# Scan kernel on one Trainium2 core: the residual rows and the gather of GpSimd moved, and ScalarE's first half of a softplus moved forward

## The chip, the cores and the metric

The kernel runs on 1 core of a Trainium2 chip. The metric is device microseconds (us) of one execution. Engines are named as in the trace: PE is TensorE, DVE is VectorE, ACT is ScalarE, POOL is GpSimd, SP is SyncE (it only issues DMAs here). Each engine works through its own list of instructions in order and waits on semaphores that others raise.

## The reference

32 sequences of 512 tokens go through an embedding, a bidirectional Mamba layer and a layer with attention and a mixture of experts. Only the first half matters here:

```
h  = take(W.T, x)                                  # 256 numbers for each token
xn = layernorm(h)
for direction in (forward, backward):              # 512 inner channels
    u, z = split(xn @ Win.T)
    uc   = silu(causal_conv4(u) + convb)
    dt   = softplus(x_dbl[:16] @ Wdt.T + bdt);  x_dbl = uc @ Wx.T  -> also B, C
    h_t  = exp(dt * A) * h_(t-1) + (dt * uc) * B_t        # scan over the 512 tokens
    y    = (sum_n C_t h_t + uc * Dp) * silu(z);  out_dir = layernorm(y @ Wout.T)
h  = h + concat(out_f, out_b) @ Wfuse.T + bfuse
```

The attention and expert layers follow from the stored rows of h and are not touched.

## The kernel before

`mamba_stage` works on one sequence at a time, in two *slots*: d = 0 is the slot in which the forward direction is scanned (t = 2s), d = 1 that of the backward one (t = 2s + 1). Two slots make a *pair*; 32 pairs make the stage. The first is written out, the other 31 are one hardware loop on every engine. While slot t is scanned on DVE, the next slot's projections, convolution and softplus are made ready, so every engine runs one slot ahead of the scan. The order on each engine is written out by hand in a function `slots` for each.

DVE in a slot: `conv` (L793, 12 instructions, from PSUM), in d = 0 then `ln_stats(s + 1)` (L769 and L773, mean and variance of the next sequence's embedding rows in tile `g`), `dead_part` (L857, L861), the `scan` (L848), `bc_product` (L801, L802), `outputs` (L866), in d = 0 `xt_low` (L780), `sums` (L904), `gate` (L913), `dead_test` (L810, L812), `softplus` in two halves (each L833, then L836), `dead_mask` (L816 to L819) and `softplus_end` (L841), which writes the step sizes `v` and raises `dt_ok`. The next slot's `conv` follows directly.

`ln_stats(s + 1)` begins with a wait that all four parts of the gather of sequence s + 1 have landed:

```
dve.wait_ge(S["gath"], 16 * TT * (s + 1))      # ln_stats(s): the four gathers of sequence s
```

POOL in d = 0: `ln_scale` (L288 to L293, four small operations on the statistics), `add_rows` (L318, a DMA that adds a finished block to the stored rows), `row_scale` (L300), `scan_inputs` (L325 and L329, four times: v times uc, and that times B). In d = 1 there is no `ln_scale`, and between `row_scale` and `scan_inputs` stand `keep_residual(s + 1)` (L307, embedding rows plus a bias into `h0c`, which SP stores) and `gather(s + 2)` (L277, a copy of the row numbers, and four indirect DMAs L280 into `g`). Sequence s + 2 is the one whose statistics DVE takes in d = 0 of the next pair. `keep_residual` reads `g`, so the gather that overwrites `g` can't go ahead of it. The wait ahead of `keep_residual` in d = 1 is on `gt_ok`, which DVE's `dead_test` raises; `scan_inputs` waits for `dt_ok`.

ACT in a slot: `front` (L420, L415, L426, in d = 0 also `ln_apply`, L391, which needs `ln_scale`), two copies of the first half (`v_copy`, L436 and L440 for each tile), `softplus_exp` of the first half (L449), in d = 0 `xt_copy` (L397), the two copies of the second half, then the sums (L457), exponential (L449), `row_var` (L383, for POOL's `row_scale`) and logarithms (L463) of both halves, `finish` (L486, which needs `row_scale`), the last convolution tap (L407), `project_copies` (L476, L477) and `decays` (L468). DVE's L833 of a half needs that half's sum and logarithm.

PE in a slot: the z projection and `x_dbl` (L608, L617), `dt_proj` (L625), `row_squares` (L667), in d = 0 `turn_x` (L593, transposes of the normalised rows), `dead_sums` (L632), the u projection of the next slot (L608, 24 matmuls, which in d = 0 need `xt_low`), `dead_count`, `state_sum`, `out_proj` (L656, which needs `finish`) and `fusion` (L677).

Of the kernel before, what the change touches and what calls it, by code (L numbers as in the profile page):

```python
# [55 lines left out]
def mamba_stage(nc, tok_ids, table, w, h1_dram):  # L56
# [6 lines left out]
    with ctx:  # L63
# [83 lines left out]
        S = {n: sem("m_" + n) for n in names}  # L147
# [104 lines left out]
        def _(pool):  # L252
# [18 lines left out]
            def gather(s):  # L271

                if not (isinstance(s, int) and s == 0):
                    pool.wait_ge(S["gath"], 16 * TT * s)
                    pool.wait_ge(S["xn_ok"], TT * s)
                    pool.wait_ge(S["h0_ok"], s)
                pool.tensor_copy(idc[:], ids[:, bass.ds(s * TT, TT)]).then_inc(S["idc_ok"], 1)  # L277
                wait_apart(pool, S["idc_ok"], s + 1)
                for j in range(TT):
                    pool.indirect_dma_start(out=g[:, j, :], out_offset=None, in_=table,  # L280
                                            in_offset=bass.IndirectOffsetOnAxis(ap=idc[:, j:j + 1].bitcast(U32), axis=0)
                                            ).then_inc(S["gath"], 16)
# [19 lines left out]
            def keep_residual(s):  # L302
                if not (isinstance(s, int) and s < 2):
                    pool.wait_ge(S["h1_st"], 16 * (s - 1))
                pool.wait_ge(S["prep_v"], 3 * DIRS + 2)
                pool.wait_ge(S["gath"], 16 * TT * (s + 1))
                pool.tensor_tensor(h0c[:, bass.ds(s % 2, 1)].squeeze(1), g[:],  # L307
                                   cvec[:].unsqueeze(1).to_broadcast([P, TT, DM]), ALU.add).then_inc(S["h0_ok"], 1)
# [11 lines left out]
            def scan_inputs(t, d):  # L320

                pool.wait_ge(S["bcast"], 16 * (t + 1))
                for m in range(MD):
                    pool.wait_ge(S["dt_ok"], t + 1)
                    pool.tensor_tensor(wk[:, m, :], v[:, m, :], uc[d][:, m, :], ALU.mult).then_inc(S["dtu_ok"], 1)  # L325
                    pool.wait_ge(S["dtu_ok"], MD * t + m + 1)
                    if not (isinstance(t, int) and t == 0):
                        pool.wait_ge(S["yz_ok"], NP * (t - 1) + m // 2 + 1)
                    pool.tensor_tensor(tp[:, m, :], wk[:, m, :], bb[d][:, 0, :], ALU.mult).then_inc(S["tp_ok"], 1)  # L329
# [7 lines left out]
            def slots(s, first):  # L337
                for d in range(DIRS):
                    t = 2 * s + d
                    if d == 0:  # L340
                        ln_scale(s + 1)
                    if not first:
                        add_rows(t - 2, d, s - 1)
                    if not (first and d == 0):
                        row_scale(t - 1)
                    if d == 1:
                        pool.wait_ge(S["gt_ok"], 2 * t + 4)
                        keep_residual(s + 1)
                        gather(s + 2)
                    scan_inputs(t + 1, 1 - d)  # L350

            slots(0, True)
            with pool.Fori(1, NSEQ) as s:
                slots(s, False)
# [8 lines left out]
        def _(act):  # L363
# [30 lines left out]
            def xt_copy(s):  # L394
                for k in range(KD):
                    act.wait_ge(S["xt_ps"], KD * s + k + 1)
                    act.activation(xt[0][:, k, :], pj[k][:], ACT.Copy).then_inc(S["xt_ok"], 1)  # L397
# [53 lines left out]
            def softplus_sum(t, halves=range(NP)):  # L451
                for h in halves:
                    mm = slice(2 * h, 2 * h + 2)
                    act.wait_ge(S["y_ok"], NP * t + h + 1)
                    if not (isinstance(t, int) and t == 0):
                        act.wait_ge(S["tp_ok"], MD * (t - 1) + 2 * h + 2)
                    act.activation(wk[:, mm, :], y[:, mm, :], ACT.Identity, bias=1.0).then_inc(S["w_ok"], 1)  # L457
# [85 lines left out]
            def slots(s, first):  # L543
                for d in range(DIRS):
                    t = 2 * s + d
                    front(t + 1, 1 - d, s + 1 if d == 0 else None)
                    more_states(t, d)
                    v_copy(t + 1, 1 - d, range(2))
                    softplus_exp(t + 1, (0,))
                    if d == 0:  # L550
                        xt_copy(s + 1)
                    v_copy(t + 1, 1 - d, range(2, MD))
                    softplus_sum(t + 1, (0,))
                    softplus_exp(t + 1, (1,))
                    if not (first and d == 0):
                        row_var(t - 1)
                    softplus_log(t + 1, (0,))
                    softplus_sum(t + 1, (1,))
                    softplus_log(t + 1, (1,))
                    if not (first and d == 0):  # L560
                        finish(t - 1, 1 - d)
                    back(t + 1, 1 - d, True)
# [1682 lines left out]
```

## Time and profile before

| | us |
|---|---|
| median of 3 runs | 4475.14 (4474.38 to 4475.82) |
| the profiled execution | 4467.49 |
| its span, first to last instruction | 4465.5 |
| scan stage without its ends, 118 to 2490 | 2372.00 |
| busy in it: DVE / PE / ACT / POOL | 2260.95 / 2209.07 / 1799.45 / 1208.97 |

A row of a timeline gives the start, the time that the instructions took, the engine, the line, and what was written from what; in brackets stands how long the engine sat idle before it, and who ended that. Successive instructions of one engine overlap by a little, so the spacing of starts tells the rate. A POOL row with DMA_INDIRECT is the time in which POOL makes up and issues the transfer, not the transfer's own.

### The profile page before, as it was taken

The numbers are of one execution on the slowest core, as the hardware profiler recorded it, in microseconds if no ns is written. First come the engines' busy times: TensorE is split into PE (matmuls) and PEld (weight loads), VectorE is DVE, ScalarE is ACT, GpSimd is POOL, SyncE is SP. The second block draws the span as 40 slices with busy tenths as digits, with TensorE's granted clock in tenths as the row PEclk, the third lists the DMA queues.
The fourth block names the chain that finished last, engine by engine and source line by source line (L and its number), as shares of the span: only waits on it lengthen the run. The fifth ranks groups of instructions, "written<-read, shape, count | busy, mean of one in ns | idle before, by whom it ended". The sixth has DMA issues, their size and how long they took to land. (4 is left out here: it accounts for less than half of the span.)

```text
span 4465.5 us, 69815 instructions
## 1 busy us (share of the span) xinstructions
PE 3979.4 (89%) x19212; PEld 2980.1 (67%) x19213; DVE 3739.2 (84%) x6988; ACT 2838.9 (64%) x4714; POOL 2380.1 (53%) x1989
## 2 busy tenths in 40 slices
PE   6999999999999999999999599999998199989998
PEld 4666666666566666666666377777777189878987
DVE  7999999999999999999999488888887266666666
ACT  5777777777777777777777466665665044444444
POOL 3445555454545454555455456666666455565565
PEclk8989888989989898889898798998898599999999
DMA  2212222222221222222222212222221355555555
GB/s 67 47 41 49 43 46 45 41 50 41 50 41 44 43 46 40 50 41 50 41 48 43 50 55 75 76 76 74 76 76 65 105 85 89 90 93 88 88 90 82
DMA packets 197949, 272.58 MB, mean 61 GB/s; under 512 B 23377, under 2 KB 142546, under 8 KB 197842
## 3 DMA queue, kind: packets, MB, share of 16 engines
q0 software_dynamic: 94720, 131.65, 16.9%
q1 hardware_dynamic: 99680, 137.43, 10.9%
q10 hardware_dynamic: 3442, 2.21, 0.2%
q8 instruction: 50, 0.82, 0.1%
q14 instruction: 57, 0.47, 0.0%
HBM read 121.07 MB, written 150.14 MB: 61 GB/s over the span
## 5 line engine op out<-in xcount | busy, mean ns | idle before, releaser
L608 PE MATMUL pj<-xt,win 128*128 128x512 f32 x3144 | 919.1, 451 | 13.5 <-DVE uc L793 10.4
L608 PEld LDWEIGHTS pj<-xt,win 128*128 128x128 f32 x3144 | 674.6, 217 | 200.4 <-issue 46.8
L2002 POOL DMA_INDIRECT out<-e_y,e_to x272 | 455.7, 1675 | 373.6 <-ACT e_y L2095 307.5
L300 POOL TENSOR_TENSOR r<-r,neg_half 128x4 f32<-128x4 f32 x64 | 91.0, 1422 | 842.4 <-ACT r L383 842.4
L793 DVE SCALAR_TENSOR_TENSOR uc<-pj,convw,uc 128x511 f32<-128x511 f32 (+2 forms) x780 | 516.8, 728 | 5.1 <-ACT uc L407 5.1
L656 PE MATMUL po<-yz,wout 128*128 128x512 f32 x1024 | 483.6, 628 | 28.0 <-ACT fb L486 28.0
L325 POOL TENSOR_TENSOR wk<-v,uc 128x512 f32<-128x512 f32 x260 | 333.0, 1281 | 246.4 <-DVE v L841 245.6
L2052 PE MATMUL e_p<-e_w,e_a 128*128 128x256 f32 x3264 | 419.8, 287 | 48.3 <-DVE e_a L2150 48.3
L2052 PEld LDWEIGHTS e_p<-e_w,e_a 128*128 128x128 f32 x3264 | 397.5, 194 | 58.8 <-DVE e_a L2150 51.5
L656 PEld LDWEIGHTS po<-yz,wout 128*128 128x128 f32 x1024 | 198.7, 199 | 310.2 <-issue 308.2
L2040 PE MATMUL e_p<-e_xt,e_w 128*128 128x512 f32 x1632 | 387.8, 394 | 6.0 <-DVE e_xt L2142 6.0
L2148 DVE CAST e_a<-e_af 128x512 fp32r<-128x512 f32 x272 | 165.7, 609 | 264.2 <-ACT e_af L2088 255.6
L329 POOL TENSOR_TENSOR tp<-wk,bb 128x512 f32<-128x512 f32 x260 | 332.9, 1281 | 30.5 <-POOL wk L325 19.9
L2040 PEld LDWEIGHTS e_p<-e_xt,e_w 128*128 128x128 f32 x1632 | 303.3, 189 | 68.8 <-issue 6.4
L677 PE MATMUL po<-wfus,fo 128*128 128x256 f32 x1024 | 238.1, 386 | 75.3 <-ACT fo L477 75.3
L1216 POOL DMA_INDIRECT expert_in<-a_xs,a_idx x256 | 249.1, 973 | 97.0 <-issue 79.7
L2095 ACT ACTIVATE e_y<-e_p,e_share 128x256 f32<-128x256 f32 x272 | 114.2, 471 | 292.6 <-PE e_p L2052 292.6
L848 DVE TENSOR_TENSOR_SCAN tp<-y,tp 128x512 f32<-128x512 f32 x256 | 291.7, 1198 | 0.0
L833 DVE SCALAR_TENSOR_TENSOR wk<-wk,lg 128x1024 f32<-128x1024 f32 x130 | 231.7, 1782 | 70.8 <-ACT lg L463 70.8
L677 PEld LDWEIGHTS po<-wfus,fo 128*128 128x128 f32 x1024 | 189.3, 190 | 151.4 <-ACT fo L477 128.3
L2088 ACT ACTIVATE e_af<-e_p 128x512 f32<-128x512 f32 x272 | 162.7, 598 | 198.1 <-PE e_p L2040 196.9
L415 ACT ACTIVATE zs<-pj 128x512 f32<-128x512 f32 x260 | 155.5, 598 | 168.9 <-PE pj L608 168.9
(246 smaller groups left out, 9173.9 us busy)
## 6 DMA issues: line engine op xcount, KB each, us to landing
e_x<-expert_in SPq DMA_DIRECT2D x138, 260.0 KB, 2.6
bb<-bc SPq DMA_DIRECT2D x65, 512.0 KB, 5.1
h_rows<-fb POOLq DMA_DIRECT2D x64, 512.0 KB, 6.4
h_rows<-h0c SPq DMA_DIRECT2D x32, 512.0 KB, 2.9
a_h<-h_rows SPq DMA_DIRECT2D x128, 128.0 KB
out<-a_bs SPq DMA_DIRECT2D x128, 128.0 KB
bc<-xd SPq DMA_DIRECT2D x65, 128.0 KB, 2.2
e_w1s<-in_moe_w POOLq DMA_DIRECT2D x10, 512.0 KB
```

The costliest lines, as they stand in the source:

```text
L325: pool.tensor_tensor(wk[:, m, :], v[:, m, :], uc[d][:, m, :], ALU.mult).then_inc(S["dtu_ok"], 1)
L329: pool.tensor_tensor(tp[:, m, :], wk[:, m, :], bb[d][:, 0, :], ALU.mult).then_inc(S["tp_ok"], 1)
L608: i = mm(pj[m][:], win[d][wp][:, k, c:c + P], xt[xp][:, k, :], start=(k == 0 and n == 0), stop=(k == KD - 1 and n == 2))
L656: i = mm(po[k][:], wout[d][:, m, k * P:(k + 1) * P], yz[:, m, :], start=(m == 0), stop=(m == MD - 1))
L677: i = mm(po[h][:, jj * DM:(jj + 1) * DM], fo[:, k, j * P:(j + 1) * P], wfus[d][:, k, :], start=(k == 0), stop=(k == KD - 1))
L793: stt(uc[d][:, m, to], pj[m][:, of], convw[d][:, m, tap:tap + 1], uc[d][:, m, to], ALU.mult, ALU.add).then_inc(S["cv"], 1)
L833: stt(wk[:, mm, :], wk[:, mm, :], 1.0, lg[:, mm, :], ALU.subtract, ALU.subtract).then_inc(S["g_ok"], 1)
L848: nc.vector.tensor_tensor_scan(tp[:, m, step], y[:, m, step], tp[:, m, step], 0.0, ALU.mult, ALU.add).then_inc(S["h_ok"], 1)
L1216: pool.indirect_dma_start(out=xd_dram, out_offset=bass.IndirectOffsetOnAxis(ap=idx[:, k, j:j + 1].bitcast(U32), axis=0), in_=xs[p][:, j, : ...
L2002: pool.indirect_dma_start(out=out, out_offset=bass.IndirectOffsetOnAxis(ap=to[n][:, j:j + 1].bitcast(U32), axis=0), in_=y[n][:, j, :], in_ ...
L2040: o = mm(p1[m][:], w1[i][wp][:, k, m * P:(m + 1) * P], xt[xp][:, k, :], start=(k == 0 and s == 0), stop=(k == KD - 1 and s == 2))
L2052: o = mm(p2[n][:, j, :], a[ap][:, m, (n * HT + j) * P:(n * HT + j + 1) * P], w2[i][wp][:, m, :], start=(m == 0 and s == 0), stop=(m == MF ...
```

## The change

POOL, slot d = 1: `keep_residual` now waits for `dt_ok` in place of `gt_ok`, the same semaphore and value that `scan_inputs` waits for behind it; and the gather stands behind `scan_inputs`. ACT: the sum of the first half stands ahead of the second half's copies in both slots, in d = 1 its logarithm too; the sum of the second half stands ahead of `row_var`.

```diff
@@ GpSimd, slots
                     if d == 1:
-                        pool.wait_ge(S["gt_ok"], 2 * t + 4)
+                        pool.wait_ge(S["dt_ok"], t + 2)
                         keep_residual(s + 1)
+                    scan_inputs(t + 1, 1 - d)
+                    if d == 1:
                         gather(s + 2)
-                    scan_inputs(t + 1, 1 - d)
@@ ScalarE, slots
                     softplus_exp(t + 1, (0,))
                     if d == 0:
                         xt_copy(s + 1)
+                    softplus_sum(t + 1, (0,))
+                    if d == 1:
+                        softplus_log(t + 1, (0,))
                     v_copy(t + 1, 1 - d, range(2, MD))
-                    softplus_sum(t + 1, (0,))
+                    if d == 0:
+                        softplus_log(t + 1, (0,))
                     softplus_exp(t + 1, (1,))
+                    softplus_sum(t + 1, (1,))
                     if not (first and d == 0):
                         row_var(t - 1)
-                    softplus_log(t + 1, (0,))
-                    softplus_sum(t + 1, (1,))
                     softplus_log(t + 1, (1,))
```

Of POOL's list, slot d = 1 of the first pair (the loop has the same order); `h0c` are the residual rows, `g` the gathered rows. Before:

```order
L300 TENSOR_TENSOR r3<-r2,neg_half 128x4
L307 TENSOR_TENSOR h0c<-g,cvec 128x1024
L277 COPY idc<-ids 128x4
L280 DMA g<-in_table,idc 128x256 x4
L325 TENSOR_TENSOR wk<-v,uc0 128x512
L329 TENSOR_TENSOR tp<-wk,bb0 128x512
```

In the changed kernel the same place reads:

```order
L300 TENSOR_TENSOR r3<-r2,neg_half 128x4
L307 TENSOR_TENSOR h0c<-g,cvec 128x1024
L325 TENSOR_TENSOR wk<-v,uc0 128x512
L329 TENSOR_TENSOR tp<-wk,bb0 128x512
L325 TENSOR_TENSOR wk<-v,uc0 128x512
L329 TENSOR_TENSOR tp<-wk,bb0 128x512
L325 TENSOR_TENSOR wk<-v,uc0 128x512
L329 TENSOR_TENSOR tp<-wk,bb0 128x512
L325 TENSOR_TENSOR wk<-v,uc0 128x512
L329 TENSOR_TENSOR tp<-wk,bb0 128x512
L277 COPY idc<-ids 128x4
L280 DMA g<-in_table,idc 128x256 x4
```

The copy of the row numbers and the four gathers moved from ahead of the eight products to behind the last of them.

Of ACT's list, slot d = 1 of the first pair, from the first half's exponential on; `y` is the exponential, `wk` the sum, `lg` the logarithm, `r2` the row variance. Before:

```order
L449 ACTIVATE y<-lg 128x1024
L436 ACTIVATE v<-pj2,bdt0 128x512
L440 ACTIVATE lg<-pj2,bdt0 128x512
L436 ACTIVATE v<-pj3,bdt0 128x512
L440 ACTIVATE lg<-pj3,bdt0 128x512
L457 ACTIVATE wk<-y 128x1024
L449 ACTIVATE y<-lg 128x1024
L383 ACTIVATE r2<-pss,eps 128x4
L463 ACTIVATE lg<-wk 128x1024
L457 ACTIVATE wk<-y 128x1024
L463 ACTIVATE lg<-wk 128x1024
```

In the changed kernel, whose lines stand one further down:

```order
L450 ACTIVATE y<-lg 128x1024
L458 ACTIVATE wk<-y 128x1024
L464 ACTIVATE lg<-wk 128x1024
L437 ACTIVATE v<-pj2,bdt0 128x512
L441 ACTIVATE lg<-pj2,bdt0 128x512
L437 ACTIVATE v<-pj3,bdt0 128x512
L441 ACTIVATE lg<-pj3,bdt0 128x512
L450 ACTIVATE y<-lg 128x1024
L458 ACTIVATE wk<-y 128x1024
L384 ACTIVATE r2<-pss,eps 128x4
L464 ACTIVATE lg<-wk 128x1024
```

The first half's sum and logarithm moved ahead of four copies and an exponential; the second logarithm is the last of the eleven in both lists.

## Rows read from the trace of the kernel before

**Rows 1.** Busy time by engine, windows view, the scan's steady stretch; last, clock and DMA.

```profile
118.00:2490.00 2372.00, 2209.07 (x8008) 1462.96 (x8007) 2260.95 (x2741) 1799.45 (x2815) 1208.97 (x933) 0.90 0.22 45
```

**Rows 2.** Groups of instructions, DVE, the same stretch: busy, mean ns, idle, releaser.

```profile
L833 DVE SCALAR_TENSOR_TENSOR wk<-wk,lg 128x1024 f32<-128x1024 f32 x125 | 225.6, 1805 | 70.4 <-ACT lg L463 70.4
```

**Rows 3.** Timeline of DVE, end of a slot d = 1, begin of d = 0.

```profile
1421.83 3.50 DVE L833 SCALAR_TENSOR_TENSOR wk<-wk,lg 128x1024 f32<-128x1024 f32 x1 [2.00 <-ACT lg L463]
...
1426.51 1.22 DVE L833 SCALAR_TENSOR_TENSOR wk<-wk,lg 128x1024 f32<-128x1024 f32 x1
...
1431.42 7.95 DVE L793 SCALAR_TENSOR_TENSOR uc<-pj,convw,uc 128x511 f32<-128x511 f32 x12
1439.30 1.39 DVE L769 BATCH_NORM_STATS2 stats<-g 128x6 f32<-128x256 f32 x4
```

**Rows 4.** Timeline of POOL, the same place.

```profile
1421.88 2.37 POOL L307 TENSOR_TENSOR h0c<-g,cvec 128x1024 f32 x1
...
1426.20 1.39 POOL L280 DMA_INDIRECT g<-in_table,idc  x1 [0.83 <-POOL idc L277]
...
1430.16 2.15 POOL L280 DMA_INDIRECT g<-in_table,idc  x1 [0.30 <-issue]
1432.62 0.95 POOL L280 DMA_INDIRECT g<-in_table,idc  x1 [0.30 <-issue]
1433.59 1.28 POOL L325 TENSOR_TENSOR wk<-v,uc 128x512 f32<-128x512 f32 x1
...
1442.92 1.27 POOL L329 TENSOR_TENSOR tp<-wk,bb 128x512 f32<-128x512 f32 x1
```

**Rows 5.** Timeline of POOL, the second gather, ahead of the first pair.

```profile
50.29 0.30 POOL L277 COPY idc<-ids 128x4 int32<-128x4 int32 x1 [0.16 <-POOL h0c L307]
51.38 1.08 POOL L280 DMA_INDIRECT g<-in_table,idc  x1 [0.79 <-POOL idc L277]
...
55.27 0.95 POOL L280 DMA_INDIRECT g<-in_table,idc  x1 [0.30 <-issue]
```

**Rows 6.** Windows of half a us behind the gather: last, DMA share and GB/s.

```profile
1434.50:1435.00 0.50, 0.00 (x0) 0.00 (x0) 0.50 (x2) 0.50 (x2) 0.37 (x1) 1.00 0.38 148
1435.00:1435.50 0.50, 0.16 (x1) 0.16 (x2) 0.50 (x2) 0.50 (x2) 0.47 (x1) 1.00 0.00 0
```

**Rows 7.** Timeline of ACT, softplus of that slot d = 1.

```profile
1416.33 0.67 ACT L436 ACTIVATE v<-pj,bdt 128x512 f32<-128x512 f32 x1
...
1418.60 1.07 ACT L457 ACTIVATE wk<-y 128x1024 f32<-128x1024 f32 x1
...
1420.64 1.08 ACT L463 ACTIVATE lg<-wk 128x1024 f32<-128x1024 f32 x1
...
1422.70 1.06 ACT L463 ACTIVATE lg<-wk 128x1024 f32<-128x1024 f32 x1
```

**Rows 8.** Timeline of all engines, slot d = 0 behind it: statistics to projection.

```profile
1444.28 0.52 POOL L288 TENSOR_SCALAR r<-mv 128x4 f32<-128x4 f32 x1
...
1448.53 2.06 ACT L391 ACTIVATE xn<-g,shift,rstd 128x256 f32<-128x256 f32 x4
...
1455.93 1.29 DVE L780 TENSOR_TENSOR xt<-pj,xt 128x512 fp32r<-128x512 f32 x2 [0.97 <-ACT xt L397]
...
1457.27 7.24 PE L608 MATMUL pj<-xt,win 128*128 128x512 f32 x24
```

**Rows 9.** Timeline of PE, first pair, behind idle time.

```profile
69.71 5.25 PE L608 MATMUL pj<-xt,win 128*128 128x512 f32 x12 [10.40 <-DVE uc L793]
...
90.57 7.82 PE L608 MATMUL pj<-xt,win 128*128 128x512 f32 x24 [0.16 <-DVE xt L780]
```

**Rows 10.** Window inside the first of these; third last, the granted clock.

```profile
72.00:73.00 1.00, 1.00 (x4) 0.81 (x3) 1.00 (x3) 0.35 (x1) 0.92 (x2) 0.50 0.00 0
```

**Rows 11.** Timeline of DVE and POOL, the end of the last slot.

```profile
2493.13 2.27 DVE L841 SCALAR_TENSOR_TENSOR v<-v,wk 128x2048 f32<-128x2048 f32 x1
...
2507.92 1.43 POOL L318 DMA_DIRECT2D h_rows<-fb  x1
```

## The prediction

> **What bounds the kernel now.** I read the windows view over the scan's steady stretch first: DVE is busy 2260.95 of 2372.00 us, PE 2209.07, ACT and POOL far less [rows 1]. DVE sets the pace there, and PE follows closely. Then the groups of DVE: of the 111 us in which it is idle, 70.4 stand before the softplus's L833, waiting for ACT's logarithm [rows 2]. Then the timelines of DVE and POOL over one pair of slots. In d = 1 DVE waits 2.00 us for that logarithm, and its first L833 then lasts 3.50 us where the second lasts 1.22; for just that time POOL runs `keep_residual` beside it (1421.88 to 1424.25) [rows 3, 4]. These are the two things that the change takes away, about 4.3 us of a pair.
>
> The same two timelines show what the change puts at risk. POOL's four gathers are issued from 1426.20 to 1433.57, and DVE asks for the gathered rows at 1439.30, right behind a convolution that began at 1431.42 [rows 3, 4]. No idle time stands before L769, so the gather is in time now, but by less than 6 us: it is the gather of this very pair that DVE asks for, not an older one.
>
> **The change part by part.** All times are from the begin of a convolution in d = 0, which starts as `v` is done; POOL is released by the same event, some 0.2 us later (its hand-overs in the rows cost 0.16 to 0.30).
>
> *The gather behind the products.* DVE reaches L769 after 1439.30 - 1431.42 = 7.88 us [rows 3]. POOL now does, from the same event: 0.2 us of hand-over; `keep_residual`, 2.37; the eight products, which take 1442.92 + 1.27 - 1433.59 = 10.60 [rows 4]; and then the gather. The gather's price has two ends. In the loop of before it takes from the end of L307 at 1424.25 to 1433.59, 9.34 us [rows 4]. Ahead of the first pair the same work, from the end of L307 (0.16 before the copy's 50.29) to 55.27 + 0.95, takes 6.09 [rows 5]. I take 6.09: in the loop only the parts beside DVE's softplus are stretched (2.15 for the third), while the fourth, wholly beside the convolution, takes 0.95 like those ahead of the loop [rows 3 to 5], and in the new place DVE has nothing to do. The last transfer of before was issued by 1433.57, and the DMA engines still move data until 1435.0 and nothing after that [rows 4, 6]: 1.43 us to land. With 0.1 for the last wait: 0.2 + 2.37 + 10.60 + 6.09 + 1.43 + 0.1 = 20.8. DVE stands still from 7.88 to 20.8, **12.9 us in each pair** (16.2 with the long gather). Behind the waiting L769 stand DVE's `dead_part`, the scan and everything else of the slot; nothing overtakes it. The first pair's statistics use a gather that is issued ahead of the loop, so 31 pairs pay.
>
> The stretched place of the gather holds two readings apart. The Trainium skill, "SBUF — State Buffer", section "Who interferes with whom", says that a VectorE instruction with two inputs in SBUF takes only the read side of what it shares with GpSimd, while making up DMA descriptors needs the write side (marked there as inferred). By that DVE's softplus would not be what stretches the gathers, and their 9.34 us would go along to the new place: rival 2 below. The trace speaks more for 6.09, as the fourth gather's 0.95 shows.
>
> *What was waited for anyway.* In d = 0 DVE also waits 0.97 us for ACT's copy before L780, and gets there at 1454.96, 15.7 us behind the begin of the statistics. The chain to that copy runs over POOL's `ln_scale`, which began only at 1444.28, when the products were done, and took 1455.93 - 1444.28 = 11.65 us to L780 [rows 3, 8]. Now POOL is free when the statistics end, about 2 us behind their begin, so the copy is there after 13.7. The 0.97 goes.
>
> *The residual rows beside the convolution* may lengthen it by nothing or by the 2.3 us that L833 lost; either way DVE reaches the same wait for the gather and the stall covers it. Without the stall, the higher end would be a loss of 2.3 in each pair. *The store of these rows* by SP starts some 10 us later; the next thing in SP's queue waits for the next slot's `x_dbl`, so nothing is late.
>
> *ACT's order in d = 1.* The first logarithm is now done after a sum (0.95) and itself (1.06) from 1416.33, at 1418.3; DVE gets to L833 at 1421.83 - 2.00 = 1419.83, so this wait and the 3.50 go. But the second logarithm has the same work ahead of it as before and still ends at 1422.70 + 1.06 = 1423.76 [rows 3, 7]. DVE, ready for the second L833 at about 1422.3, now waits until 1423.9, where the second L833 of before began at 1426.51. **The gain is 2.6 us in each of 32 pairs**, not 4.3. In d = 0 L833 has no wait to lose. `row_var` and with it `finish` come later by two instructions of ACT, some 2 us less what the logarithm covered; I count up to 1 us, and PE's `out_proj` behind it falls into d = 0, where the stall covers it. The u projection's third and fourth tile in d = 1 wait for later copies, some 0.4 us, which PE regains before DVE asks.
>
> *PE's clock.* Held back by the gather, the transposes and the u projection of d = 0 come up to 13 us later, and PE, out of work after `row_squares`, is idle longer. The 24 matmuls of the u projection take 7.24 us in the loop [rows 8]. Behind a shorter idle time in the first pair they took 7.82; behind 10.40 us idle, twelve took 5.25, at a granted clock of 0.50, which is 1.2 GHz [rows 9, 10]: 24 at that level all through would take 10.5. So the price lies between 0 and 3.3 us a pair; I take 0.6, from the row of 7.82, since there too the clock was still to rise within the 24. It reaches DVE through the second logarithm of d = 1.
>
> *The end.* After the last slot POOL still gathers before it may issue the last `add_rows`: 2493.13 + 2.27 + 0.2 + 2.37 + 10.60 + 6.09 = 2514.7 against 2507.92 [rows 11], 6.8 us later, once, and the next stage waits for it.
>
> *The sum:* 31 x (12.9 - 0.97 + 0.6) - 32 x 2.6 + 6.8 = 388 - 83 + 7 = +312 us. The profiled execution took 4467.49 us, 2 us beside its span of 4465.5; the median of the runs is 4475.14, 7.65 above it. 4467.5 + 312 + 7.65 = 4787 on the scale of the median; rounded, **4785**.
>
> **The rivals.**
>
> 1. *My forecast*: DVE waits for the gather some 13 us in each pair. 4735 to 4835.
> 2. *The gather keeps the loop's pace.* 3.25 us more in each of 31 pairs, +101: 4886. For it: every gather of the loop is stretched alike. Against it: 0.95 beside the convolution.
> 3. *PE becomes the second bound.* With the u projection all at 1.2 GHz, 3.3 in place of 0.6: 31 x 2.7 = +84: 4869. The Trainium skill, "TensorE: Matmul & The Clock Gate", section "HAM oscillation — how this bites in real kernels", says that waits between bursts of matmuls make the clock fall, and the next burst begins at the low level; the 5.25 us row agrees. Against it: the transposes and `dead_sums` run ahead of the projection and the clock may rise early.
> 4. *The softplus wait goes altogether.* If ACT starts its copies of d = 1 earlier, DVE gains 4.3 instead of 2.6: 32 x 1.7 = 54 less, 4731. Against it: PE's work of that slot still starts from DVE's own `xt_low`, so nobody gets a head start.
> 5. *Faster: the gather does not hold DVE.* If the rows land within 7.9 us of the convolution's begin, only the gains stand: 4475 - 83 + 7 = 4399. For that the first gather would have to be issued while POOL is still at its first product, since issue and landing alone take 7.5 us. POOL takes its list in order and DVE's wait counts all four gathers, so I see no way for it.
>
> **How the numbers follow.** Rival 1 has 0.66, 2 has 0.12, 3 has 0.10, 4 has 0.10, 5 has 0.02. The range reaches from just below rival 4 to rival 2: 4715 to 4890. A measurement of this kernel can tell about 0.2% from no change, 9 us. Only rival 5 lies on the faster side; between it and the rest there is room for no change with 0.01. Slower: 0.97.
>
> **What would show it.** In the timeline of DVE, L769 has idle time of about 13 us before it in each pair but the first, ended by the DMA into `g`; the gathers start some 14 us behind the convolution's begin and take 0.95 to 1.1 us each. `keep_residual` begins with the convolution, and no first L833 lasts 3.5 us. Before the *second* L833 of d = 1 stand about 1.6 us, ended by ACT's logarithm. No idle time stands before L780. PE has an idle stretch of 8 to 14 us ahead of its transposes and a granted clock of half behind it. A pair takes about 10 us more than before. The forecast is wrong if L769 starts right behind the convolution, or if the stall is there and the pair still isn't longer; it is wrong in size if the gathers take over 1.3 us each, or if `dead_mask` or the second L833 waits 3 us or more.

## The result: slower by 6.8%

The changed kernel takes 4782.84 us (median of 8 runs, 4778.42 to 4786.91), the kernel before 4477.71 in the same comparison (8 runs, 4474.38 to 4483.24). The ratio is 1.068, 95% interval 1.0668 to 1.0692: 305 us more. The profiled execution took 4772.53 us (span 4770.6), 305.0 more than that of before. The forecast was 4785. Below, a *pair* is two slots, d = 0 and d = 1; its length is read from the starts of DVE's convolutions in the timeline, as a mean over the loop's 31 pairs.

| | d = 0 | d = 1 | pair |
|---|---|---|---|
| before | 37.55 | 38.38 | 75.92 |
| after | 49.85 | 35.72 | 85.57 |
| difference | +12.30 | -2.65 | +9.65 |

31 x 9.65 = 299. The last slot d = 1 stands outside these 31: from its convolution's start to its L845 (L841 before) it takes 33.93 us for 36.95, 3.0 less. The end behind it takes 8.3 more, the slots ahead of the loop 1.0 more: together 305.

### The profile page after: what moved, and what is told of

It reads as the page before. It is cut to its first block and busy times, and to the rows that moved or that the text cites. A ratio compares the mean times of both kernels' runs of the same rounds, so it can differ in the third digit from the quotient of the medians.

```text
span 4770.6 us, 69815 instructions
## 1 busy us (share of the span) xinstructions
PE 4035.7 (85%) x19212; PEld 3024.1 (63%) x19213; DVE 3652.4 (77%) x6988; ACT 2862.9 (60%) x4714; POOL 2198.8 (46%) x1989
## 5 line engine op out<-in xcount | busy, mean ns | idle before, releaser
L612 PE MATMUL pj<-xt,win 128*128 128x512 f32 x3144 | 906.5, 447 | 67.6 <-DVE xt L784 56.8
L660 PE MATMUL po<-yz,wout 128*128 128x512 f32 x1024 | 503.7, 649 | 55.3 <-ACT fb L487 55.3
L300 POOL TENSOR_TENSOR r<-r,neg_half 128x4 f32<-128x4 f32 x64 | 69.9, 1092 | 941.0 <-ACT r L384 941.0
L660 PEld LDWEIGHTS po<-yz,wout 128*128 128x128 f32 x1024 | 208.5, 210 | 348.3 <-issue 345.9
L773 DVE BATCH_NORM_STATS2 stats<-g 128x6 f32<-128x256 f32 x132 | 46.4, 414 | 418.1 <-DMA g<-in_table,idc 418.1
L477 ACT ACTIVATE sq<-po 128x512 f32<-128x512 f32 x128 | 76.4, 597 | 364.9 <-PE po L660 364.9
L671 PE MATMUL pss<-ones,sq 128*128 128x1 f32 x1024 | 175.9, 302 | 132.3 <-DVE qq L861 132.3
L671 PEld LDWEIGHTS pss<-ones,sq 128*128 128x128 f32 x1024 | 170.7, 260 | 182.3 <-DVE qq L861 158.0
```

Of the source, the lines that this page charges most:

```text
L612: i = mm(pj[m][:], win[d][wp][:, k, c:c + P], xt[xp][:, k, :], start=(k == 0 and n == 0), stop=(k == KD - 1 and n == 2))
L660: i = mm(po[k][:], wout[d][:, m, k * P:(k + 1) * P], yz[:, m, :], start=(m == 0), stop=(m == MD - 1))
L671: i = mm(pss[:, j:j + 1], sq[:, k, j * P:(j + 1) * P], ones[:, 0:1], start=(k == 0), stop=(k == KD - 1))
```

## The profile after

First the stretch of the scan's loop, by windows (columns: window, its length, then busy us of PE, PEld, DVE, ACT, POOL, the granted clock, DMA share, GB/s). DVE, which was busy 95% of its stretch [rows 1], is busy 81%, and PE 85%. The engine that was the bound now waits.

```profile
118.00:2800.00 2682.00, 2272.59 (x8030) 1509.35 (x8029) 2180.64 (x2748) 1828.02 (x2823) 1037.39 (x936) 0.86 0.19 40
```

DVE's groups of that stretch say for what (count, busy us, mean ns, idle us ahead of it, releaser):

```profile
L773 DVE BATCH_NORM_STATS2 stats<-g 128x6 f32<-128x256 f32 x124 | 43.6, 414 | 415.7 <-DMA g<-in_table,idc 415.7
L837 DVE SCALAR_TENSOR_TENSOR wk<-wk,lg 128x1024 f32<-128x1024 f32 x126 | 154.2, 1224 | 57.3 <-ACT lg L464 57.3
L797 DVE SCALAR_TENSOR_TENSOR uc<-pj,convw,uc 128x511 f32<-128x511 f32 x744 | 492.8, 728 | 0.0
L865 DVE SCALAR_TENSOR_TENSOR qq<-qq,dp,uc 128x512 f32<-128x512 f32 x248 | 180.2, 786 | 0.0
L784 DVE TENSOR_TENSOR xt<-pj,xt 128x512 fp32r<-128x512 f32 x62 | 40.0, 686 | 1.0
```

L773 is L769 of before: 415.7 us of idle time in 31 pairs, 13.4 each, where there was none. The softplus's first operation is down from a mean of 1805 ns [rows 2] to 1224, and its waits from 70.4 to 57.3 us. The last row: the wait ahead of `xt_low` is gone (1.0 in all; 20.9 before).

The same place in the timelines of DVE and POOL as in [rows 3, 4]:

```profile
1411.92 1.23 DVE L837 SCALAR_TENSOR_TENSOR wk<-wk,lg 128x1024 f32<-128x1024 f32 x1
...
1415.98 1.23 DVE L837 SCALAR_TENSOR_TENSOR wk<-wk,lg 128x1024 f32<-128x1024 f32 x1 [1.57 <-ACT lg L464]
...
1420.90 7.95 DVE L797 SCALAR_TENSOR_TENSOR uc<-pj,convw,uc 128x511 f32<-128x511 f32 x12
1442.31 1.41 DVE L773 BATCH_NORM_STATS2 stats<-g 128x6 f32<-128x256 f32 x4 [13.46 <-DMA g<-in_table,idc]
```

```profile
1421.29 2.36 POOL L307 TENSOR_TENSOR h0c<-g,cvec 128x1024 f32 x1 [5.24 <-DVE v L845]
1423.61 1.27 POOL L325 TENSOR_TENSOR wk<-v,uc 128x512 f32<-128x512 f32 x1
...
1432.89 1.29 POOL L329 TENSOR_TENSOR tp<-wk,bb 128x512 f32<-128x512 f32 x1
1434.12 0.19 POOL L277 COPY idc<-ids 128x4 int32 x1
1435.14 1.13 POOL L280 DMA_INDIRECT g<-in_table,idc  x1 [0.83 <-POOL idc L277]
...
1439.13 0.94 POOL L280 DMA_INDIRECT g<-in_table,idc  x1 [0.30 <-issue]
```

The residual rows begin with the convolution, eight products follow, and the last of four gathers is issued by 1440.07, 19.17 us behind the convolution's begin. DVE starts 2.24 us after that; in the other pairs it is 1.95 to 2.36 us, and 4.27 in the last. The issue of a gather takes 0.94 to 1.13 us here, so the whole gather is 5.95 us, not the 9.34 of the loop before.

PE's clock around the stall (third last column), then PE's rows behind it:

```profile
1446.00:1454.00 8.00, 5.81 (x24) 4.92 (x24) 7.97 (x10) 7.50 (x12) 1.76 (x3) 0.50 0.51 66
1454.00:1462.00 8.00, 5.04 (x16) 4.34 (x17) 7.91 (x8) 7.60 (x11) 1.15 (x1) 0.51 0.00 0
```

```profile
1446.62 3.58 PE L671 MATMUL pss<-ones,sq 128*128 128x1 f32 x16 [4.38 <-DVE qq L861]
...
1458.82 7.12 PE L612 MATMUL pj<-xt,win 128*128 128x512 f32 x24 [1.79 <-DVE xt L784]
```

The granted clock is at the 1.2 GHz level for some 16 us, and still the u projection is no slower: 7.12 us here, 7.24 in [rows 8]. For the kernel before has the low level in that place too, ahead of its u projection at 1457.27 and into it:

```profile
1455.40:1457.20 1.80, 1.80 (x9) 1.78 (x8) 1.27 (x3) 1.80 (x5) 0.00 (x0) 0.50 0.42 65
1457.20:1459.00 1.80, 1.80 (x5) 1.45 (x5) 1.80 (x3) 1.80 (x4) 0.00 (x0) 0.50 0.00 0
```

PE has no idle stretch of 8 to 14 us ahead of its transposes: `row_squares` (L671) stand behind DVE's wait too, and PE idles 4.38 us ahead of them and 0.94 us ahead of the transposes.

At the end (POOL; [rows 11] before) the first `add_rows` is issued 21.27 us behind the last L845 at 2790.18, which was 14.79; the second follows 8.54 us later instead of 6.69, as it waits for the first one's landing:

```profile
2811.45 1.48 POOL L318 DMA_DIRECT2D h_rows<-fb  x1
...
2819.99 1.35 POOL L318 DMA_DIRECT2D h_rows<-fb  x1 [5.99 <-DMA h_rows<-fb]
```

## The experiments

The theory (A): DVE's wait is nothing but what stands in POOL's list ahead of the gather's last landing, and the gains in d = 1 are small beside it. The rivals differ by run. All in one table, each against the kernel before in its own comparison; the convolution spacing gives the lengths.

| | us | ratio to before, 95% interval | d = 0 | d = 1 | pair |
|---|---|---|---|---|---|
| pool_only | 4825.88 | 1.0776 (1.0731 to 1.0820) | 50.78 | 36.14 | 86.92 |
| act_only | 4560.22 | 1.0179 (1.0163 to 1.0196) | 40.52 | 37.98 | 78.50 |
| gather_mid | 4629.76 | 1.0332 (1.0314 to 1.0349) | 44.41 | 36.25 | 80.66 |
| gather_ahead | 4665.77 | 1.0427 (1.0409 to 1.0445) | 45.23 | 36.61 | 81.84 |
| gather_split | 4602.34 | 1.0286 (1.0269 to 1.0303) | 43.60 | 36.13 | 79.73 |
| pool_only_bc_late | 4775.92 | 1.0671 (1.0653 to 1.0689) | 49.73 | 35.77 | 85.50 |
| slot_early | 4524.53 | 1.0099 (1.0082 to 1.0116) | 41.15 | 36.26 | 77.41 |
| slot_early_rv | 4485.23 | 1.0019 (1.0009 to 1.0028) | 40.07 | 36.22 | 76.29 |
| xt_first | 4492.14 | 1.0013 (1.0002 to 1.0024) | 40.74 | 36.05 | 76.79 |
| xt_first_table | 4555.59 | 1.0164 (1.0147 to 1.0181) | 42.02 | 36.42 | 78.44 |
| finish_early | 4453.17 | 0.9943 (0.9926 to 0.9959) | 38.43 | 36.65 | 75.08 |
| before_finish_early | 4443.23 | 0.9924 (0.9907 to 0.9941) | 38.17 | 36.79 | 74.96 |

### The two halves

**pool_only**: POOL's half of the change, with ACT's order as before.

> POOL's half of the change alone, ACT in the order of before. Theory A (DVE's wait for the gather is POOL's work between the convolution's begin and the landing, and ACT's half is worth only what the second logarithm allows): the wait before the statistics stays at 13.4 us in 31 pairs. In d = 1 the first L833 still waits some 2 us for the first logarithm, but lasts 1.22 instead of 3.50, so d = 1 is 2.3 us shorter than before against 2.65 with both halves: 31 x 12.3 - 32 x 2.3 + 8 = +316, about 4793 us, some 10 above the changed kernel. Rival B (ACT's order gives what d = 1 gained, and the residual rows' place gives nothing): d = 1 as before, 38.4 us, +389, about 4867.

4825.88 us. POOL's half brings the whole loss, and in d = 1 also most of the gain: -2.24 of -2.65. It is slower than the whole change, because from the middle of the loop on the wait is some 15.5 us instead of 13.2. DVE, POOL and SP (SPq rows are the issue of a DMA) in such a pair:

```profile
2321.52 1.40 DVE L770 BATCH_NORM_STATS2 stats<-g 128x6 f32<-128x256 f32 x4 [15.65 <-DMA g<-in_table,idc]
```

```profile
2316.15 0.95 POOL L280 DMA_INDIRECT g<-in_table,idc  x1 [0.30 <-issue]
```

```profile
2313.45 0.50 SPq L200 DMA_DIRECT2D bc<-xd  x1
2315.83 0.39 SPq L202 DMA_DIRECT2D bb<-bc  x1
```

The rows land 4.42 us behind the last issue, with SP's store of B and C and their broadcast issued amid the gather; in the changed kernel ACT and PE are later, and so are these two. The same run shows both cases. In its first 17 pairs with the wait the broadcast is issued 0.03 to 1.07 us behind the end of the last gather's issue, and the rows land in 1.86 to 2.73 us. From the nineteenth on it is issued 1.2 to 1.7 us ahead of that (0.56 in the last), and they land in 4.0 to 4.4 us (7.3 in the last). The eighteenth fits neither: 3.6 us, with the broadcast 0.07 us behind.

**act_only**: ACT's half, POOL as before.

> ACT's half alone, POOL in the order of before. Theory A: the row variance comes 2 us later, so the residual rows now start at about the time of the second L833 of d = 1, and everything that POOL does behind them comes 2 to 4 us later. If the second L833 starts first, d = 1 gains 2.6; if the residual rows do, they hold it for 2.3 and the gain is some 0.4. Either way the eight products end about 4.6 us later behind the convolution's begin, since that begin is earlier and the gather still stands ahead of them; the layer norm's chain over POOL, ACT and PE then makes DVE wait before L780 for some 5 us instead of 0.7. 31 x 4.6 - 32 x 2.6 = +60 or, held, +130: 4540 to 4610 us, slower than before. Rival B: ACT's half is a plain gain of 2.6 us in 32 pairs, about 4393 us.

4560.22 us, inside theory A's range: ACT's half alone is a loss too. DVE and POOL in d = 1:

```profile
1390.89 1.23 DVE L836 SCALAR_TENSOR_TENSOR wk<-wk,lg 128x1024 f32<-128x1024 f32 x1 [1.98 <-ACT lg L463]
1392.15 3.26 DVE L839 TENSOR_TENSOR wk<-y,wk 128x1024 f32<-128x1024 f32 x1
```

```profile
1390.94 3.38 POOL L307 TENSOR_TENSOR h0c<-g,cvec 128x1024 f32 x1
```

The residual rows still run beside the softplus; they now stretch the second half's subtraction (3.26 for 1.22) instead of the first half's. The products come later, so L864 costs 1128 ns in the mean where before it was 853. Not as expected: the wait before `xt_low` grew only to 1.5 us a pair, not to 5; the loss stands in L864.

### Where the gather stands in POOL's list

**gather_mid**: the gather behind the fourth of the eight products.

```
                     scan_inputs(t + 1, 1 - d, range(2))
                     if d == 1:
                         gather(s + 2)
                     scan_inputs(t + 1, 1 - d, range(2, MD))
```

> The changed kernel with the gather behind the fourth of the eight products instead of behind the eighth: 5.3 us less of POOL's work ahead of it. Theory A: the wait before the statistics falls from 13.4 to about 7.6 us (5.3 for the products, and some 0.5 since the rows land ahead of the broadcast of B and C); the products behind it end 19.3 us behind the convolution's begin, which makes DVE wait up to 0.5 us before L780. 31 x 5.5 = 170 less than the changed kernel: about 4613 us. Rival B (the stall has a cause other than the queue ahead of the gather, such as the residual rows beside the convolution): no change, 4783.

The mean wait is 7.98 us (expected 7.6), the time 4629.76 (expected 4613): four products less ahead of the gather, 5.4 us less waiting. Theory A.

**gather_ahead**: the gather right behind the residual rows, ahead of all products.

```
                         keep_residual(s + 1)
+                        gather(s + 2)
                     scan_inputs(t + 1, 1 - d)
-                    if d == 1:
-                        gather(s + 2)
```

> The changed kernel, with the gather right behind the residual rows and ahead of all eight products. Theory A (the stall is nothing but POOL's list ahead of the gather's last landing, 10.6 us of it the products): statistics wait 0.2 + 2.37 + 6.09 + 1.5 to 2.2 - 7.9 = 2.3 to 3.0 us. The products are done 6.1 us later than before, ln_scale behind them too, so a wait of about 5 us for ACT's copy stands before xt_low. d = 0 about 44.5 us, d = 1 36.2, a pair 80.7: 4620 to 4645. Theory B (DVE overtakes nothing, but POOL's gather beside the convolution is stretched as in the loop of before, 9.34): the wait is 5.5 to 6.3, d = 0 47 to 48, 4710 to 4745.

The wait came out as in theory A: 2.98 in the mean, 2.48 at the least. The time, 4665.77, is 20 us above theory A's range: less waiting than gather_mid and yet slower. The wait before `xt_low` is 2.5, not 5, but the four L864 of DVE's `dead_part` take 6.19 us where they take 2.73 in the changed kernel, with no products beside them. POOL's last gather and last product, and DVE's rows of that slot:

```profile
1458.03 0.95 POOL L280 DMA_INDIRECT g<-in_table,idc  x1 [0.30 <-issue]
...
1469.06 1.60 POOL L329 TENSOR_TENSOR tp<-wk,bb 128x512 f32<-128x512 f32 x1
```

```profile
1460.84 1.41 DVE L772 BATCH_NORM_STATS2 stats<-g 128x6 f32<-128x256 f32 x4 [2.82 <-DMA g<-in_table,idc]
...
1465.01 6.19 DVE L864 SCALAR_TENSOR_TENSOR qq<-qq,dp,uc 128x512 f32<-128x512 f32 x4
```

The products cost DVE nothing beside the convolution; pushed past it, they do.

**gather_split**: as gather_ahead, but only the first four products follow at once, then `ln_scale`, then the other four.

> As gather_ahead, but of the eight products only the first four follow the gather at once; ln_scale then comes in POOL's list, and the other four behind it. Theory A (in gather_ahead the rest of the loss is ln_scale behind the products): the wait before xt_low falls from about 5 us to under 1, the wait before the statistics stays 2.3 to 3.0, d = 0 is 39 to 41 us, d = 1 36.2, a pair 75.4 to 77.2: 4465 to 4525. Theory B (ACT and PE bound a pair at some 77 us, as slot_early looked): 4520 to 4530, with DVE waiting for ACT or PE at xt_low or the softplus for what it does not wait elsewhere. Theory C (the products beside DVE's dead_part and statistics cost as much as they free): over 4560.

Theory C: 4602.34. The wait before `xt_low` is gone (1.0 us in all), that before the statistics is 3.0, as expected; but the later products now run beside DVE's scan. Its group, with a mean of 1571 ns where the other kernels show 1200, and one slot of it:

```profile
L853 DVE TENSOR_TENSOR_SCAN tp<-y,tp 128x512 f32<-128x512 f32 x252 | 381.3, 1571 | 0.0
```

```profile
1435.47 7.70 DVE L853 TENSOR_TENSOR_SCAN tp<-y,tp 128x512 f32<-128x512 f32 x4
```

7.70 us for 4.56: 3.1 us a pair. In all three places the wait for the gather shrinks as POOL's list says, and from gather_ahead on the work that it displaces gets in DVE's way.

### How the rows land

**pool_only_bc_late**: pool_only, with SP's store and broadcast held in d = 0 until the statistics are done.

```
+                if stats is not None:
+                    wait_apart(sp, S["st_ok"], stats)
```

> As pool_only (only GpSimd's half of the change), but SP's store of B and C and their broadcast wait, in d = 0, until DVE's statistics are done, so that they cannot meet the gather's last transfers. Theory A (the longer stalls of pool_only, 15.65 us against about 13, are the gather's landing beside those two transfers): the wait before the statistics is 12.5 to 13.0 in every pair, a pair some 1.3 to 1.5 us shorter, 4775 to 4790. Theory B (the landing is long for another reason): the time of pool_only, 4815 to 4835, with stalls of 14 to 15.65.

Theory A: 4775.92, and the waits of some 15.5 us are gone: 13.1 to 13.3 in nearly every pair. The landing is 1.92 us behind the last issue (2292.78 to 2294.70), against 4.42 in pool_only:

```profile
2291.83 0.95 POOL L282 DMA_INDIRECT g<-in_table,idc  x1 [0.30 <-issue]
```

```profile
2294.70 1.40 DVE L772 BATCH_NORM_STATS2 stats<-g 128x6 f32<-128x256 f32 x4 [13.16 <-DMA g<-in_table,idc]
```

In the changed kernel the landing is 2.24 in the pair shown, with the broadcast's issue at 1441.25 amid it. Whether the broadcast adds to it there is not shown: in pool_only rows also landed in 1.9 to 2.0 us with the broadcast issued amid it.

### One slot earlier

**slot_early**: the changed kernel with residual rows and gather in the slot d = 0, half a pair ahead.

```
-                    if d == 1:
+                    if d == 0:
                         pool.wait_ge(S["dt_ok"], t + 2)
                         keep_residual(s + 1)
                     scan_inputs(t + 1, 1 - d)
-                    if d == 1:
+                    if d == 0:
                         gather(s + 2)
```

> The changed kernel with the residual rows and the gather a slot earlier: residual rows at the begin of the convolution in d = 1 (POOL's slot d = 0), the gather behind the eight products of that slot, some 36 us ahead of the statistics that need it. Theory A: no wait before the statistics; both gains stay (the 3.50 us of L833 and the first logarithm), the wait before L780 goes, because POOL is free for the layer norm 2 us earlier. Products that end 2.4 us later in d = 1 hold L861 there by up to 1 us. 32 x (-2.65 - 0.7 + 0 to 1) = -75 to -107: 4370 to 4400 us, faster than both. Gathers beside DVE's scan and its products of two tiles in SBUF show whether those stretch the issue (up to 2 us each) or not (0.95). Rival B (residual rows beside the convolution hold it up by 2.3 us): about 4445.

A miss. No wait stands before the statistics, and d = 1 has its gain, but d = 0 is 41.15 us and the kernel slower than before. DVE's groups:

```profile
L773 DVE BATCH_NORM_STATS2 stats<-g 128x6 f32<-128x256 f32 x124 | 42.9, 399 | 0.0
L784 DVE TENSOR_TENSOR xt<-pj,xt 128x512 fp32r<-128x512 f32 x62 | 39.9, 685 | 146.7 <-ACT xt L398 146.7
L865 DVE SCALAR_TENSOR_TENSOR qq<-qq,dp,uc 128x512 f32<-128x512 f32 x244 | 235.7, 1026 | 0.0
```

The wait has moved to `xt_low`: 146.7 us, 4.7 a pair, for ACT's copy of the transposed rows. A second loss stands in DVE's own work: in d = 1 the products now follow the residual rows and reach into `dead_part`, and L865 (L861 before) takes a mean of 1026 ns for 853, 1.4 us a pair with eight of them, where the expectation allowed up to 1. So removing the gather's wait does not by itself let the gains of d = 1 stand.

**slot_early_rv**: the same with `row_var` ahead of ACT's second sum again.

```
-                    softplus_sum(t + 1, (1,))
                     if not (first and d == 0):
                         row_var(t - 1)
+                    softplus_sum(t + 1, (1,))
```

> As slot_early (residual rows and gather one slot earlier), but ACT's row_var stands ahead of the second half's sum again, as in the kernel before. Theory A (slot_early lost its gain in part because row_var behind that sum delays finish and, behind it, PE's out_proj): the idle time of ACT's finish behind POOL's power (38.5 us in slot_early) and PE's wait of out_proj for finish (48.1 us) go back to the sizes of before (about 15 and 25 us), DVE's wait for ACT's copy before xt_low falls from a mean of 4.7 us to 3.5, a pair is 1 to 1.5 us shorter: 4475 to 4495. Theory B (ACT and PE together bound a pair at some 77 us whatever row_var's place): 4515 to 4530.

Theory A: 36 us less by the ratios to before (1.0019 for 1.0099). PE's wait of `out_proj` for `finish` fell from 51 to 31.5 us, the wait before `xt_low` from 4.7 to 3.8. That is the price of the change's placing of `row_var` once nothing covers it. What remains is told by the timelines of ACT and PE ahead of that copy:

```profile
1456.40 0.60 ACT L416 ACTIVATE zs<-pj 128x512 f32<-128x512 f32 x1 [0.69 <-PE pj L612]
1456.89 2.06 ACT L392 ACTIVATE xn<-g,shift,rstd 128x256 f32<-128x256 f32 x4
...
1463.68 1.06 ACT L398 ACTIVATE xt<-pj 128x512 fp32r<-128x512 f32 x2
```

```profile
1453.05 3.32 PE L612 MATMUL pj<-xt,win 128*128 128x512 f32 x12
...
1461.59 2.27 PE L597 MATMUL pj<-ident,xn 128*128 128x128 f32 x8 [1.43 <-ACT lg L441]
```

POOL's `shift` is there at 1449.84 and nobody waits for it: ACT comes to the normalisation straight from the z tiles, which PE hands it one by one. From 1456.40 to the copy ACT has no gap, and PE waits 1.43 us for ACT ahead of its transposes. So the copy hangs on a chain that runs from PE's z tiles over ACT's list; POOL and the gather are not on it.

### PE's list

**xt_first**: slot_early_rv with ACT's copy of xt ahead of the first exponential in d = 0. **xt_first_table**: also ACT's table load behind that copy.

```
                     v_copy(t + 1, 1 - d, range(2))
-                    softplus_exp(t + 1, (0,))
                     if d == 0:
                         xt_copy(s + 1)
+                    softplus_exp(t + 1, (0,))
```

> slot_early_rv with ACT's copy of the transposed rows (L398) ahead of the first half's exponential in d = 0, by one instruction of 1.06 us. Theory A (with the gather out of the way the list PE and ACT work through sets the pair's length, and this copy stands on it): DVE's wait before xt_low falls from a mean of 3.8 us to 2.7 to 3.0, PE's u projection starts some 1 us earlier, a pair is 0.7 to 1.0 us shorter, 4452 to 4465. Theory B (DVE's list, whose busy time is unchanged, or the later logarithm sets it): the wait only moves, 4480 to 4490.

> xt_first, and in d = 0 ACT's table load of 1.28 us behind these copies instead of ahead of the v copies, so that the transposes get their PSUM tiles 1.28 us earlier too. Theory A (as for xt_first): DVE's wait before xt_low 1.3 to 1.8 us, another 1.0 to 1.3 us off a pair, 4410 to 4430. Theory B: 4470 to 4490, with DVE waiting for the first logarithm of d = 0, which is now some 1 us later, or for nothing while PE waits.

Both missed theory A. xt_first took 4492.14, about where slot_early_rv is (1.0013 and 1.0019 of before): the wait before `xt_low` is still 113 us in all. In the new place ACT comes to the copy before PE has turned all rows, so the second half of the copy waits for PE, and the second half of `xt_low` for that copy:

```profile
1470.46 0.60 ACT L398 ACTIVATE xt<-pj 128x512 fp32r<-128x512 f32 x1
1471.62 0.60 ACT L398 ACTIVATE xt<-pj 128x512 fp32r<-128x512 f32 x1 [0.56 <-PE pj L597]
```

```profile
1472.25 0.69 DVE L784 TENSOR_TENSOR xt<-pj,xt 128x512 fp32r<-128x512 f32 x1 [0.47 <-ACT xt L398]
```

In the mean over the pairs DVE begins `xt_low` 26.2 us behind the convolution's begin (26.7 in slot_early_rv), but PE begins its u projection at 28.4 (28.1). PE did not get the rows earlier, so this run doesn't tell what an earlier u projection is worth. The ten executions of xt_first reach from 4474.11 us, at a mean granted clock of 0.896, to 4504.14, at 0.887; the profiled one is the longest. Whether the clock sets the time there or follows from it, no run takes apart. xt_first_table took 63 us more than xt_first: DVE's wait for the logarithms rose from 25.2 to 76.8 us and PE's wait for `finish` from 31.5 to 79.3, since the table load now delays the softplus and all behind it.

**finish_early**: slot_early_rv, with `row_var` as early as ACT can have it, and PE's `out_proj` waiting for the two copies of `finish` that read its tile instead of for all four.

```
                     v_copy(t + 1, 1 - d, range(2))
+                    if not (first and d == 0):
+                        row_var(t - 1)
...
-                    if k == 0 and not (isinstance(t, int) and t == 0):
-                        pe.wait_ge(S["fin_ok"], TT * t)
+                    if not (isinstance(t, int) and t == 0):
+                        pe.wait_ge(S["fin_ok"], TT * (t - 1) + 2 * (k + 1))
```

> slot_early_rv with ACT's row_var as early as its input allows (behind the first two v copies), and PE's out_proj waiting per tile for the copies of finish that read that tile, so that its first half may start after two of the four copies instead of all. Theory A (with the gather out of the way PE's list, 94 of 100 busy, sets the pair's length, and its wait for finish stands on it): that wait, 1.2 to 1.8 us in most pairs, shrinks to under 0.8, a pair is 0.4 to 1.0 us shorter, 4455 to 4475. Theory B (PE's idle time is slack): 4480 to 4490.

4453.17: 34 us less than slot_early_rv by the ratios (0.9943 for 1.0019), and faster than the kernel before. PE's group of `out_proj` and DVE's of `xt_low`:

```profile
L660 PE MATMUL po<-yz,wout 128*128 128x512 f32 x992 | 443.9, 600 | 17.3 <-ACT fb L487 17.3
L784 DVE TENSOR_TENSOR xt<-pj,xt 128x512 fp32r<-128x512 f32 x62 | 39.9, 686 | 65.8 <-ACT xt L398 65.8
```

In slot_early_rv the first row has 470.7 us, 630 ns and 31.5 idle, the second 116.5. DVE's own operations last as long as in slot_early_rv (L837 1223 ns, L865 1030 in both); the pair is 1.21 us shorter, and the wait before `xt_low` 1.64. So what bounds the pair there lies outside DVE's list, on the chain over PE and ACT. The run has an earlier `row_var` on ACT and a finer wait on PE at once, and none has one of them alone.

**before_finish_early**: the same edit on the kernel before.

> The kernel before with the same edit of row_var and out_proj, and nothing of the change. Theory A (before too PE's list and DVE's are so close that both stand on the path): a pair 0.3 to 0.8 us shorter, 4453 to 4470. Theory B (in the kernel before DVE alone sets the pace, as the prediction read it): the time of before, 4470 to 4485.

4443.23, the fastest of all kernels here, 36 us below before. But it does not prove what theory A says of it. With `row_var` early POOL's power (L300) no longer stands ahead of the residual rows, and these fall into DVE's own wait for the logarithm. DVE's timeline and POOL's:

```profile
1403.98 1.22 DVE L833 SCALAR_TENSOR_TENSOR wk<-wk,lg 128x1024 f32<-128x1024 f32 x1 [3.21 <-ACT lg L463]
```

```profile
1401.09 2.39 POOL L307 TENSOR_TENSOR h0c<-g,cvec 128x1024 f32 x1 [2.08 <-DVE dgt L812]
```

and DVE's and PE's groups:

```profile
L833 DVE SCALAR_TENSOR_TENSOR wk<-wk,lg 128x1024 f32<-128x1024 f32 x124 | 161.8, 1305 | 78.4 <-ACT lg L463 78.4
L656 PE MATMUL po<-yz,wout 128*128 128x512 f32 x992 | 442.2, 599 | 4.8 <-ACT fb L486 4.8
```

The first operation of the softplus is down to a mean of 1305 ns from 1805, PE's wait to 4.8 us from 28.0. On DVE's list the gain is all in the first: four such operations a pair are 2.0 us shorter, while DVE's waits grew, before `xt_low` from 20.9 to 48.2 us and for the logarithm from 70.4 to 78.4, 1.1 us a pair. d = 1, where the residual rows run, is 1.6 us shorter and d = 0 is 0.6 longer. So the residual rows out of the softplus's way show as the gain here, as they did in the change; what the shorter wait of PE adds, by keeping DVE's waits from growing more, stays open. So does which of the two edits, `row_var` or the per-tile wait, does what.

## Why the prediction came out, point by point

- *The wait before the statistics*: 12.9 us forecast, 13.4 measured, in 31 pairs and not in the first. POOL's part was right to 0.1 us (last issue done at 19.17 us, 19.26 by the sum). The landing was mis-sized: 1.43 + 0.1 taken from the DMA share of [rows 6], 2.24 measured. The share falling to zero is not yet DVE starting: even with no transfer of B and C beside it the landing is 1.86 to 1.92 in the pairs shown (gather_ahead, pool_only_bc_late). In gather_ahead the share is zero from 1460.4 on, 1.4 us behind the last issue as forecast, and DVE starts at 1460.84: the last wait is 0.4 us, not 0.1. What the rest of 0.3 is stays open.
- *The gather's price* was 6.09 against 9.34: 5.95 measured. Rival 2 falls. The inference in the Trainium skill, "SBUF — State Buffer", section "Who interferes with whom" (a two-input VectorE instruction takes the read side only and leaves descriptor making alone), does not hold for these gathers: their issues take 0.94 to 1.13 us beside the idle DVE or the convolution, and up to 2.15 beside the softplus [rows 4]. An indirect issue also has the row numbers `idc` in SBUF among its inputs, so the runs do not tell which part of the issue is held up.
- *The residual rows beside the convolution* were taken as nothing to 2.3 us: nothing; 728 ns a convolution instruction, 727 in gather_ahead and act_only.
- *The 0.97 us before `xt_low`* went, but it was 20.9 / 31 = 0.67 in the mean, and the chain that I gave for it was the wrong one in the pair shown. I led it over POOL's `ln_scale` behind the products. In [rows 8] ACT's L391 has no idle time before it, so ACT was not waiting for POOL there; it was held by PE's z tiles. In 15 of the loop's 31 pairs ACT did wait for POOL's `shift`, 12.2 us in all. The forecast did not suffer, since in the changed kernel the chain does run over `ln_scale`.
- *PE's clock*, +0.6 us a pair, was wrong. The low level came (0.50 in the rows above), as in rival 3. It agrees with the Trainium skill, "TensorE: Matmul & The Clock Gate", section "HAM oscillation — how this bites in real kernels", by which waits between bursts of matmuls make the clock fall. Here PE idles 4.38 us ahead of `row_squares`, and the level is low behind that. But the kernel before had it in the same place: from its first matmul to `dead_count`, the u projection of d = 0 took a mean of 7.69 us before and 7.22 after. I took one pair's 7.24 for the loop's mean, and counted a price that was already paid. PE's idle time was misplaced as well: I had `row_squares` ahead of it, and they stand behind DVE's wait. Rival 3 falls too.
- *The gain in d = 1*: 2.6 forecast, 2.65 measured, the second logarithm being the limit (its wait: 1.57 in the pair shown, 1.8 in the mean, 1.6 forecast). Rival 4 falls. pool_only shows that 2.24 of it come from moving the residual rows; act_only brings 0.40.
- *Not counted*: L865 fell from a mean of 853 to 786 ns, as no products run beside it while DVE stands still: 8 x 0.067 = 0.5 us a pair.
- *The end*: 6.8 forecast, 8.33 measured; 6.5 of it are the first `add_rows`, the other 1.85 its landing, for which the second waits.

So the pair's 9.65 is 9.93 less a clock term of 0.6 that wasn't there and 0.5 of L865, plus 0.5 of landing and 0.3 of the smaller wait: part of the agreement is of errors that cancel.

The step that failed most stood in rival 5, which left the gains of d = 1 standing (4399) if the gather didn't hold DVE. slot_early comes nearest to that case and took 4524.53: a pair has 2.3 us less in L833 and 1.9 less waiting for the logarithm, but 4.1 more waiting for ACT's copy and 1.4 more in L865. "DVE sets the pace there, and PE follows closely" was too weak a reading of [rows 1]: with PE busy 93% of the loop and waiting only for short hand-overs, what DVE's list gains can come back as a wait for the chain over PE and ACT. A second buffer for the gathered rows, which would let the gather be issued long ahead, was not tried.

## What to carry to other kernels

An in-order queue that feeds a wait is priced as a sum: whatever is put ahead of the transfer, from the event that starts the queue to the landing, against the time at which the consumer arrives. Where two engines are both over 90% busy, look for the waits of the second one before counting a gain on the first; in slot_early_rv 2.3 us a pair less in DVE's softplus, of which 1.4 came back in L865, brought nothing, and an earlier `row_var` on ACT with a finer wait on PE then brought 34 us without changing DVE's work. To name what holds an instruction, follow the releaser of the releaser: an engine without idle time before the instruction was not waiting for anyone else.

## What the runs showed of the hardware

- A POOL operation on SBUF beside a DVE operation with both inputs in SBUF stretches it: L839 3.26 us for 1.22 beside L307, four L864 6.19 for 2.73 and four scans 7.70 for 4.56 beside the products. DVE operations that read one input from PSUM (the convolution, 727 or 728 ns in every kernel) were not stretched. This agrees with a sentence of the Trainium skill, "SBUF — State Buffer", section "Who interferes with whom": a VectorE instruction with two SBUF inputs contends with a GpSimd instruction that reads SBUF. New to me was that the scan is stretched too.
- The issue of an indirect gather is stretched beside such DVE work, while a DVE operation beside it is not seen to lose: 2.15 us for 0.94 beside L841 in the kernel before, and L841 takes 2.27 us in every kernel.
- Rows gathered from DRAM land 1.9 us behind the last issue with no transfer of B and C beside them, and 4.0 to 4.4 us with that store and a 512 KB broadcast issued amid the gather. In the gather_ahead kernel the twentieth of the 31 waits was 0.8 us longer than its neighbours and the last 2.2; in the other kernels with this wait these two are longer than their neighbours too. In gather_mid the twentieth loses its 0.7 us ahead of the first issue (1.57 us idle for 0.84) and the last its 2.2 in the landing (4.19 for 1.9). Why is open.
